# Attention by block-diagonal products: another order of the columns, and layernorm scales formed from the raw half moments

## The edit

The columns of `xbd` go from 64 + 4 columns, each with a stride of four words, to five runs of 16 contiguous words: four head slots, and a fifth run in which 4 of 16 columns hold ones for the sums and 12 hold nothing. So a product has 80 columns in place of 68, and x is read in its own order, without the copy `xp` whose channels were reordered. The masks of a chunk are two operations of 128x1024 in place of four of 128x512; a chunk's two reciprocals are one. VectorE no longer aggregates moments: it forms the negated sum and the difference of the means of the two halves that the statistics hold, and GpSimd forms the variance from them and the raw half sums of squares.

```diff
-MW = SLOT_C + HS
+MW = SLOT_C + HC
...
-    x_blk = xp.rearrange("(h u) (b j) c -> h (u b) j c", h=HALVES, j=J)
+    x_blk = x.rearrange("(h u) (b j) c -> h (u b) j c", h=HALVES, j=J)
...
-        xbd = sb("xbd", [P, 2, CB + 1, MW, NG])
-        am = sb("am", [P, 2, NG, CB, 2, J])
+        xbd = sb("xbd", [P, 2, CB + 1, HS + 1, NG, HC])
+        am = sb("am", [P, 2, CB * NG, 2, J])
...
-                    sp.dma_start(xbd[32 * k:32 * k + 32, q, :, HC * k:HC * k + HC, :].rearrange("p b r g -> p b (r g)"),
+                    sp.dma_start(xbd[32 * k:32 * k + 32, q, :, k].rearrange("p b g r -> p b (g r)"),
...
-            def scales(n, q, mv_, rstd_, shift_, k, lo, hi):
-                w = hi - lo
-                nc.gpsimd.tensor_tensor(rstd_[:, q, lo:hi], mv_[:, q, lo:hi, 1], eps[:, 0:w], ALU.add).then_inc(s[f"var{k}_ok"], 1)
-                nc.gpsimd.tensor_tensor(shift_[:, q, lo:hi], zero[:, 0:w], mv_[:, q, lo:hi, 0], ALU.subtract).then_inc(s[f"var{k}_ok"], 1)
-                po.wait_ge(s[f"var{k}_ok"], n * 2 + 2)
-                nc.gpsimd.tensor_tensor(rstd_[:, q, lo:hi], rstd_[:, q, lo:hi], neg_half[:, 0:w], ALU.pow).then_inc(s[f"dev{k}_ok"], 1)
+            def scales(n, q, total_, apart_, by, rstd_, shift_, k, lo, hi):
+                part = slice(lo, hi)
+                nc.gpsimd.tensor_tensor(apart_[:, q, part], apart_[:, q, part], apart_[:, q, part], ALU.mult).then_inc(s[f"var{k}_ok"], 1)
+                nc.gpsimd.tensor_scalar(by[:, q, part], total_[:, q, part, 1], -1.0 / 64, 4 * EPS, ALU.mult, ALU.add).then_inc(s[f"var{k}_ok"], 1)
+                po.wait_ge(s[f"var{k}_ok"], n * 3 + 2)
+                nc.gpsimd.tensor_tensor(by[:, q, part], by[:, q, part], apart_[:, q, part], ALU.add).then_inc(s[f"var{k}_ok"], 1)
+                po.wait_ge(s[f"var{k}_ok"], n * 3 + 3)
+                nc.gpsimd.tensor_tensor(by[:, q, part], by[:, q, part], neg_half[:, 0:hi - lo], ALU.pow).then_inc(s[f"dev{k}_ok"], 1)
                 po.wait_ge(s[f"dev{k}_ok"], n + 1)
-                nc.gpsimd.tensor_tensor(shift_[:, q, lo:hi], shift_[:, q, lo:hi], rstd_[:, q, lo:hi], ALU.mult).then_inc(s[f"norm{k}_ok"], 1)
+                nc.gpsimd.tensor_tensor(rstd_[:, q, part], by[:, q, part], by[:, q, part], ALU.add).then_inc(s[f"norm{k}_ok"], 1)
+                nc.gpsimd.tensor_tensor(shift_[:, q, part], total_[:, q, part, 0], by[:, q, part], ALU.mult).then_inc(s[f"norm{k}_ok"], 1)
...
+            def joined(st_, total_, apart_, q, part, ok):
+                nc.vector.scalar_tensor_tensor(total_[:, q, part], st_[:, q, part, 1:3], -1.0, st_[:, q, part, 4:6],
+                                               ALU.mult, ALU.subtract).then_inc(s[ok], 1)
+                nc.vector.tensor_tensor(apart_[:, q, part], st_[:, q, part, 1], st_[:, q, part, 4], ALU.subtract).then_inc(s[ok], 1)
...
-                for g in range(NG):
+                H = CB // 2 * NG
+                for t in range(2):
                     nc.vector.tensor_tensor(
-                        am[:, q, g],
-                        probs[:, bass.ds(i * CB, CB), g, None, :].to_broadcast([P, CB, 2, J]),
-                        mask[:, None].to_broadcast([P, CB, 2, J]), ALU.mult).then_inc(s["am_ok"], 1)
+                        am[:, q, t * H:(t + 1) * H],
+                        probs[:, bass.ds(i * CB + t * (CB // 2), CB // 2)].rearrange("p b g j -> p (b g) j")[:, :, None, :].to_broadcast([P, H, 2, J]),
+                        mask[:, None].to_broadcast([P, H, 2, J]), ALU.mult).then_inc(s["am_ok"], 1)
...
-                    nc.vector.reciprocal(rs[:, t].rearrange("p (k g) -> p g k", g=NG),
-                                         pv[:, :, SLOT_C:MW]).then_inc(s["rs_ok"], 1)
-                    ve.wait_ge(s["rs_ok"], m + 1)
+                nc.vector.reciprocal(rs[:].rearrange("p t (k g) -> p t g k", g=NG), den).then_inc(s["rs_ok"], 1)
...
-                    wait_apart(ve, s["ve_passed"], s["st2_ok"], m + 1)
-                    nc.vector.bn_aggr(mv2[:, q, t], st2[:, q, t]).then_inc(s["mv2_ok"], 1)
...
             def product_step(h, i):
                 at(h, i + 1, masked)
                 at(h, i - 1, divided)
+                if 0 <= i - 1 < NCH + 2:
+                    joined23(h, i - 1)
                 at(h, i - 2, moments3)
...
+                pe.wait_ge(s["am_ok"], n * 2 + t + 1)
                 for g in range(NG):
-                    pe.wait_ge(s["am_ok"], n * NG + g + 1)
...
-                                                   am[:, q, g, e, side], xbd[:, q, e + side, :, g],
+                                                   am[:, q, e * NG + g, side], xbd[:, q, e + side, :, g, :],
```

More of the change, by code:

```diff
@@ L48, in wait_apart, with build_program @@
     eng.sem_inc(passed, 1)
-def build_program(nc, x, xp, wd, gw, wsh, wdn, we, out):
+def build_program(nc, x, wd, gw, wsh, wdn, we, out):
     first_d = nc.dram_tensor("first_stores", [8, P, 4], F32).ap()
@@ L83, in build_program @@
         sh = Shared(nc, sems, split, turned, ynt_d, shgate, pb)
-        attention(nc, x, xp, wd, gw, wsh, wdn, split, raw, rows, sems, turned, sh, xn_d, yn_d, ynt_d, x2_d, ident, ones, neg_half, eps, logits, top, banks, pb)
+        attention(nc, x, wd, gw, wsh, wdn, split, raw, rows, sems, turned, sh, xn_d, yn_d, ynt_d, x2_d, ident, ones, neg_half, eps, logits, top, banks, pb)
         work = Area(ctx, nc, "work", 3 * 8192)
@@ L164, in skewed, with attention @@
         step(i, i % 2)
-def attention(nc, x, xp, wd, gw, wsh, wdn, split, raw, rows, sems, turned, sh, xn_d, yn_d, ynt_d, x2_d, ident, ones, neg_half, eps, logits, top, banks, pb):
-    x_blk = xp.rearrange("(h u) (b j) c -> h (u b) j c", h=HALVES, j=J)
+def attention(nc, x, wd, gw, wsh, wdn, split, raw, rows, sems, turned, sh, xn_d, yn_d, ynt_d, x2_d, ident, ones, neg_half, eps, logits, top, banks, pb):
+    x_blk = x.rearrange("(h u) (b j) c -> h (u b) j c", h=HALVES, j=J)
     x_nat = x.rearrange("a (n p) c -> (a n) p c", p=P)
@@ L185, in attention @@
         st = sb("st", [P, 2, 2, 6])
-        mv = sb("mv", [P, 2, 2, 2])
+        total = sb("total", [P, 2, 2, 2])
+        apart = sb("apart", [P, 2, 2])
+        spread_by = sb("spread_by", [P, 2, 2])
         rstd = sb("rstd", [P, 2, 2])
@@ L197, in attention @@
         av = sb("av", [P, 2, 2, C])
-        st2 = sb("st2", [P, 2, 2, 6])
-        mv2 = sb("mv2", [P, 2, 4, 2])
+        st2 = sb("st2", [P, 2, 4, 6])
+        total2 = sb("total2", [P, 2, 4, 2])
+        apart2 = sb("apart2", [P, 2, 4])
+        spread_by2 = sb("spread_by2", [P, 2, 4])
         rstd2 = sb("rstd2", [P, 2, 4])
@@ L202, in attention @@
         x2 = sb("x2", [P, 2, 2, C])
-        st3 = sb("st3", [P, 2, 2, 6])
         yn = sb("yn", [P, 2, 2, C])
@@ L211, in attention @@
         graw, draw = raw
-        zero = sb("zero", [P, C])
         names = """ve_passed sp_passed w_in0 w_in1 w_hi w_lo zeros consts ident_ok places_ok gw_in padded
-            x_in0 x_in1 st_ok mv_ok var_ok dev_ok norm_ok xn_ok xn_out0 xn_out1
+            x_in0 x_in1 st_ok sum_ok var_ok dev_ok norm_ok xn_ok xn_out0 xn_out1
             psx_full xth_ok xtl_ok psl_full mx_ok sub_ok exp_ok pse_full probs_ok
-            xs_in0 xs_in1 am_ok pso_full rs_ok av_ok st2_ok mv2_ok var2_ok dev2_ok norm2_ok
-            z_ok xr_in0 xr_in1 x2_ok st3_ok mv3_ok yn_ok psy_full ynt_ok psg_full lg_ok
+            xs_in0 xs_in1 am_ok pso_full rs_ok av_ok st2_ok sum2_ok  var2_ok dev2_ok norm2_ok
+            z_ok xr_in0 xr_in1 x2_ok st3_ok yn_ok psy_full ynt_ok psg_full lg_ok
             x2_out0 x2_out1 yn_out0 yn_out1 ynt_out0 ynt_out1 ynt_first0 ynt_first1 g_in g_hi""".split()
@@ L222, in attention @@
         psx_pair, psl_pair, pse_pair = pb[0], (banks[:, 1:3], banks[:, 3:5]), banks[:, 5:7]
+        pso_pair = banks[:, 0:2], banks[:, 2:4]
         pso, psy = (pb[0:2], pb[2:4]), (pb[7][:, 0:C], pb[7][:, C:2 * C])
@@ L300, in taps_step @@
                     for a in range(BATCH):
-                        sp.dma_start(xn_d[a, 0], zero[0:J, 0:C]).then_inc(s["padded"], 16)
+                        sp.dma_start(xn_d[a, 0], av[0:J, 0, 0]).then_inc(s["padded"], 16)
             def product_step(h, i):
@@ L321, in _ @@
         def _(po):
-            nc.gpsimd.memset(zero[:], 0.0).then_inc(s["zeros"], 1)
+            nc.gpsimd.memset(av[0:J, 0, 0], 0.0).then_inc(s["zeros"], 1)
             nc.gpsimd.memset(neg_half[:], -0.5).then_inc(s["consts"], 1)
-            nc.gpsimd.memset(eps[:], EPS).then_inc(s["consts"], 1)
             nc.gpsimd.memset(ident[:], 0.0).then_inc(s["consts"], 1)
             po.wait_ge(s["zeros"], 1)
-            po.wait_ge(s["consts"], 3)
+            po.wait_ge(s["consts"], 2)
             nc.gpsimd.affine_select(out=ident[:], in_=ident[:], compare_op=ALU.not_equal, fill=1.0, base=0,
@@ L339, in places @@
                     nc.gpsimd.iota(top.iota[:], pattern=[[-1, E]], base=E, channel_multiplier=0).then_inc(s["consts"], 1)
+                    nc.gpsimd.memset(eps[:], EPS).then_inc(s["consts"], 1)
```

(69 more changed lines are left out.)

## The program it belongs to

```python
def _layernorm(x, eps=1e-05):
    m, v = jnp.mean(x, -1, keepdims=True), jnp.var(x, -1, keepdims=True)
    return (x - m) / jnp.sqrt(v + eps)

xn = _layernorm(x)
w = softmax((xn @ w_lin.T).reshape(B, T, 16, 31))          # 31 weights per token and head
out[b, t, h] = sum over k of w[b, t, h, k] * xn[b, t - 30 + k, h]   # 16 channels per head, zeros ahead of t = 0
x = x + _layernorm(out)
x = x + _layernorm(ffn(_layernorm(x)))                      # 16 experts, top 2, and a shared expert
```

## The kernel as it stood

| | |
|---|---|
| median of 3 runs | 1023.7 us (1021.46 to 1030.9) |
| the profiled execution's own time, its span | 1028.7 us, 1026.9 us |
| busy, share of the span | PE 92%, PEld 81%, DVE 82%, ACT 51%, POOL 55% |
| products L660, first and last start | 90.6 and 363.2 us |
| first products of two chunks that follow each other late in the first half | 154.81 and 160.63 us |

### Profiler output for the unedited kernel

How to read it: one execution, slowest core, us unless ns; L and a number is a source line. 1 busy time by engine, 2 the same in 40 slices (tenths; PEclk the granted TensorE clock), 3 DMA queues, 4 the chain that set the end, 5 groups by cost and what they waited for, 6 DMA issues and landing times.

```text
span 1026.9 us, 26709 instructions
## 1 busy us (share of the span) xinstructions
PE 948.8 (92%) x9256; PEld 836.0 (81%) x9256; DVE 841.0 (82%) x2182; ACT 525.1 (51%) x1213; POOL 563.0 (55%) x811
## 2 busy tenths in 40 slices
PE   4997899799789978899999999999999999999995
PEld 3786788687678866678888889999999888888884
DVE  4997998788799866888888578888888688888888
ACT  4893345678334444434333555555555355445552
POOL 3451555622055440047887466666564388786774
PEclk9998999899899969999999999999999999999998
DMA  5633578733268851022231375565667546755654
GB/s 156 183 114 72 168 218 257 238 114 114 67 172 217 250 183 65 22 81 88 88 90 60 95 176 173 180 176 178 178 178 160 189 132 223 224 179 184 188 176 154
DMA packets 155809, 158.16 MB, mean 154 GB/s; under 512 B 52528, under 2 KB 135600, under 8 KB 155696
## 3 DMA queue, kind: packets, MB, share of 16 engines
q1 hardware_dynamic: 137648, 113.98, 36.2%
q0 software_dynamic: 13056, 35.67, 13.2%
q10 hardware_dynamic: 4992, 6.95, 2.3%
HBM read 91.90 MB, written 64.63 MB: 152 GB/s over the span
## 4 chain that ended last, share of the span: by engine, by line
PE 35%; DVE 18%; ACT 4%; issue 2%; DMA 1%; POOL 1%; SPq 0%; DVEq 0%; POOLq 0%; ACTq 0%
PE bank L1244 11%; PE bank L781 10%; PE bank L797 5%; PE bank L1260 5%; PE bank L1229 3%; DVE hf L761 3%; DVE hl L767 2%; DVE in_blk L1065 2%; ACT hh L744 2%; DVE in_blk L1064 2%; PE bank L1253 1%; DVE cx L1490 1%; DVE el L1072 1%; DVE cff L1442 1%; DVE cff L1447 1%
## 5 line engine op out<-in xcount | busy, mean ns | idle before, releaser
L836 POOL DMA_INDIRECT xg<-yn_scratch,ids x144 | 137.7, 956 | 87.8 <-PE bank L1229 68.0
L1381 POOL DMA_INDIRECT cy<-expert_rows,slots x128 | 140.2, 1095 | 57.3 <-issue 37.3
L781 PE MATMUL bank<-yh,gh 128*128 128x512 f32 x352 | 141.8, 403 | 11.5 <-DVE hf L761 11.5
L744 ACT ACTIVATE hh<-hf 128x512 fp32r<-128x512 f32 x96 | 60.7, 633 | 177.6 <-DVE hf L761 177.6
L660 PE MATMUL bank<-xbd,am 128*32 128x68 f32 x4096 | 138.3, 304 | 13.4 <-DMA xbd<-xn_scratch 8.1
L781 PE MATMUL bank<-yh,gl 128*128 128x512 f32 x352 | 141.6, 402 | 0.0
L781 PE MATMUL bank<-yl,gh 128*128 128x512 f32 x352 | 140.3, 399 | 0.0
L660 PEld LDWEIGHTS bank<-xbd,am 128*32 128x32 f32 x4096 | 122.9, 130 | 21.0 <-issue 10.0
L938 POOL TENSOR_SCALAR in_row<-col,row_f 128x128 bf16<-128x128 bf16 x128 | 92.8, 741 | 77.4 <-DVE row_f L1049 49.9
L797 PE MATMUL bank<-dh,hh 128*128 128x256 f32 x384 | 108.8, 289 | 3.0 <-DVE hh L767 2.7
L797 PE MATMUL bank<-dl,hh 128*128 128x256 f32 x384 | 105.7, 280 | 0.0
(11 more groups left out here) (185 smaller groups left out, 2623.8 us busy)
## 6 DMA issues: line engine op xcount, KB each, us to landing
expert_rows<-yo SPq DMA_DIRECT2D x144, 128.0 KB
xbd<-xn_scratch SPq DMA_DIRECT2D x128, 72.0 KB, 2.4
xt<-xp SPq DMA_DIRECT2D x32, 256.0 KB, 2.9
xn_scratch<-xn SPq DMA_DIRECT2D x64, 128.0 KB, 2.8
xr<-x SPq DMA_DIRECT2D x32, 256.0 KB, 3.7
x_scratch<-x SPq DMA_DIRECT2D x32, 256.0 KB, 3.7
yn_scratch<-yn SPq DMA_DIRECT2D x32, 256.0 KB, 3.7
ynt_scratch<-ynt SPq DMA_DIRECT2D x32, 256.0 KB, 4.6
```

The source lines that it names most:

```text
L744: self.nc.scalar.activation(self.hh[0:f, g], self.hf[0:f, k], ACT.Copy).then_inc(self.s["hh_ok"], 1)
L781: ins = self.nc.tensor.matmul(self.pb[2 * k + half][:], w[:, c, col:col + P], y[:, n % 2, c, :], start=(j == 0), stop=(j == 5))
L836: return nc.gpsimd.indirect_dma_start(out=to, out_offset=None, in_=yn_d.rearrange("n p c -> (n p) c"), in_offset=bass.IndirectOffsetOnAxis ...
L1381: nc.gpsimd.indirect_dma_start(out=y[:, r, t, j], out_offset=None, in_=yg_d, in_offset=bass.IndirectOffsetOnAxis(ap=slots[:, 2 * unit + t, ...
```

## On the chip

Change in run time: +4.5%.

The kernel became slower: 1072.2 us median of 4 runs (1069.25 to 1074.55) against 1025.4 us of the kernel before in the same comparison, a ratio of 1.045 with a 95% interval of 1.039 to 1.051. The profiled execution took 1070.2 us, its span is 1068.4 us, 41.5 us more than before. The products of the attention, which started between 90.6 and 363.2 us, now start between 91.9 and 404.9 us: this part of the kernel, which holds the two product stretches and the taps of the second half between them, grew by 40.4 of the 41.5 us.

What follows compares the result with a forecast made beforehand. VectorE was taken to bound the early chunks of the product stretches, TensorE the late ones: 1023.7 - 6 (early chunks) + 2 (80 columns), about 1020 us. Predicted 1019 us, range 1005 to 1032.

Steps and rivals of the forecast that it cites:

- GpSimd's chain: Before the square root in the product stretches: grows by about 0.3 us beside its power of 1018 ns.
- The limit: Product stretches: VectorE holds early chunks, before the router's work joins (19.31 of 20 us); TensorE the later (20.00).
- VectorE's saving: Per chunk of the product stretches: masks 0.15 us, one reciprocal of 248 ns, aggregations 0.3 us; together about 0.65 us.
- The columns: Late chunks: 80 columns for 68 add 1 ns a product, 128 ns a chunk, 2 us over two stretches.
- the strongest way to a slower kernel: Products paced by columns: up to 39.8 ns each, late chunks 0.77 us longer; 1035 us; slower-by-over-1% chance 0.18.
- its way to a faster kernel: If the former four-word stride slowed the read: 30 ns a product, about 1010 us; faster-by-over-1% chance 0.32.

## Looking back

### Why the prediction was wrong

**The cause.** The change cost 47 us (1025.4 to 1072.2) because GpSimd's scales went from 2.07 to 4.06 us a chunk, and they lie in a closed loop that sets the pace of the product stretches: scales (GpSimd), two passes of ScalarE, residual (GpSimd), next scales. The loop went from 5.80 to 7.76 us a chunk. Eleven such steps in each of the two halves took 64.1 and 67.2 us before and 85.4 and 85.8 us after: 39.8 of the 41.5 us by which the profiled executions differ. (Twenty-two times 1.96 us would be 43 us; in the second half of the kernel before, two steps had already taken 7.99 and 6.75 us.) With the old variance put back, and all else of the change kept, the kernel took 1023.7 us, as before (ratio 0.998, interval 0.995 to 1.000). In the six kernels the loop is the scales and 3.70 to 3.73 us more: with scales of 2.00, 2.07, 2.29, 2.47, 3.11 and 4.06 us it took 5.71, 5.80, 5.99, 6.20, 6.81 and 7.76 us.

**Why the scales doubled.** Not by their number. A mask multiplication on VectorE, which reads two tiles of SBUF, holds an operation of GpSimd that starts beside it until it ends. In the kernel before, the power started 0.32 us ahead of the masks and only one short multiplication fell beside them. The new variance has one more dependent operation ahead of the power, and VectorE reaches the masks earlier, since it no longer aggregates there; so an addition of 128x4 values took 1.13 us in place of 0.20, and the power 1.87 us in place of 1.02. With the masks moved behind VectorE's division and its sums and differences of the half moments, all operations the same, these were 0.20 and 1.02 us and the kernel took 1030.2 us: 42 of the 47 us. The remainder fits the longer chain, which adds 0.2 us to the loop (5.99 against 5.80 us), some 4 us over 22 steps; no run shows it apart. With four masks of half the size the addition took 0.60 us and the kernel 1048.8 us; with masks of a quarter, the rest of the masking left out, 0.33 and 1027.0 us in one run. The hold follows the length of one mask.

The page "SBUF — State Buffer" of the Trainium skill, section "Who interferes with whom", says that a VectorE instruction with two SBUF inputs contends with a GpSimd instruction that reads SBUF. By that rule the masks are the operations that hold GpSimd and the statistics, with one input, are not. This case's traces agree: with the masks moved, the scales ran beside the statistics, the reciprocal and the division at 0.20 us an operation, and the power at 1.02 us, as in the kernel before.

**The step that failed: GpSimd's chain.** The prediction let the part ahead of the square root (the power) grow by 0.3 us a chunk. From the first of the scales to the start of the power it went from 0.42 to 1.76 us, and the power itself grew by 0.85 us; the whole chain grew by 1.99 us. For the operations alone the 0.3 us was near: with the masks out of the way the power started 0.84 us after the first operation, 0.42 us later than before. (The whole chain then was only 0.2 us longer, 2.29 against 2.07, because its last multiplication was no longer held.) What was missed is that durations of small GpSimd operations are not fixed; the trace before showed it already, with the same last multiplication of scales at 0.55 us beside a mask and 0.20 us elsewhere. The prediction did see that ScalarE's pass and the residual hang on the scales with little slack, and kept 0.2 us of the saving back for it; it did not follow them round to the next scales.

**The limit was misread.** The prediction called VectorE the limit of the early chunks and TensorE that of the late ones, from busy shares of 19.31 and 20.00 of 20 us. They were full, but the loop of GpSimd and ScalarE took just as long, 5.80 us a chunk, and its engines show only 62% and 28% busy in 100 to 120 us, for each waits for the other. So relief of VectorE and TensorE could give nothing. With the old variance and all the rest of the change, VectorE's work in a chunk is 5.47 us in place of 5.80 and TensorE's products are cheaper; the loop is 5.71 us, and the time is the old one. One step of that kernel (start:end, length, then busy us of TensorE, its weight loads, VectorE, ScalarE and GpSimd, then the granted clock):

```profile
155.95:161.66 5.71, 4.22 (x143) 3.65 (x142) 5.31 (x13) 2.87 (x8) 3.21 (x7) 1.00 0.88 255
```

TensorE is busy for 4.22 of 5.71 us, at a granted clock of 1.00, where it had been full, and the step is as long as before but for 0.09 us.

**VectorE's saving was right in size, in part by luck.** About 0.65 us a chunk was forecast (0.15 for the masks, 0.25 for a reciprocal and 0.3 for the aggregations, which add up to 0.70). A chunk without its waits now takes 7.76 - 2.47 - 0.18 = 5.11 us, where it was dense at 5.80: 0.69 us less. By the spacing of VectorE's operations in the two traces the parts are about 0.13, 0.20 and 0.42 us, so two that were too high made up for one that was too low. All of it went into VectorE's wait for the residual.

**The columns went the other way.** The prediction gave 1 ns more for a product of 80 columns in place of 68, and as the strongest way to a slower kernel 39.8 ns. In fact 64 products took 2.19 us before and 1.31 us after, both at a granted clock of 1.00:

```profile
154.81 2.19 PE L660 MATMUL bank<-xbd,am 128*32 128x68 f32 x64
...
167.01 1.31 PE L669 MATMUL bank<-xbd,am 128*32 128x80 f32 x64
```

That is 34 against 20 ns for each, though there are more columns. The step that failed there was to read 33.8 ns, near the load's 30.0, as a pace set by the weight load. The loads had only kept step with slow products: beside 64 products in 1.31 us the loads took 1.13 us in place of 1.9. The weights are read in runs of 32 as before and the columns are more, so the former stride of the moving rows is the likeliest cost that is left; it is argued, not shown. The prediction had named this stride as its way to a faster kernel, with 30 ns a product and about 1010 us: the pace went that way, and further, but the time did not follow, since TensorE did not set the chunk.

The page "Advanced Engine Details and Errata" of the Trainium skill, section "SBUF Cachelines", states lines of 16 bytes in SBUF and a penalty where each access goes to another line. A stride of four float32 words is such a case; the traces agree in direction (34 to 20 ns), and no run here changed the stride alone.

TensorE's lower clock, 0.70 in 140 to 160 us, is not the cause: TensorE was busy in 13.96 of these 20 us, the loop's step was 7.77 us where the products ran at a granted clock of 0.50 (from 159.25 us) and 7.76 us where they ran at 1.00 (from 167.02 us), and the kernel with the old variance has the same products in the old time.

### What to carry to other kernels

Before an operation is moved to GpSimd, see what VectorE does at that moment: beside the masks, two-input operations of VectorE on SBUF, an addition of 0.2 us took until the mask that ran was over, 1.13 us. Look for closed loops between two half-idle engines, by following one chunk from an operation to its next occurrence; here the loop's length was the chunk's in every kernel, from 5.71 to 7.76 us, and no busy share showed it. Where such a hold can't be avoided, order VectorE's step so that its long two-input operations fall while GpSimd waits: that alone was worth 42 us here. Look then for what they fall beside instead, for a GpSimd operation of 128x256 values that started first held a mask just as well.

### What the runs showed of the hardware

- The hold goes both ways. In the changed kernel VectorE's masks were never held (1206 to 1226 ns in all 64 cases), but its subtraction of 128x4 values took 0.71 us in place of 0.16 where it met the residual, 128x256 values on GpSimd. In the kernel before, two masks of 512 that began while a residual ran took 1.23 and 1.24 us in place of 0.68; with the masks moved, four of 1024 took 1.75 us in place of 1.22. The longest stand last of the three durations (shortest, median, longest, in ns), first of the kernel before, then of the one with the masks moved:

```profile
L448 DVE TENSOR_TENSOR am<-probs,mask x128: 657/683/1240, 89.7 to 355.2; 128x512 f32<-128x512 f32 x128
...
L464 DVE TENSOR_TENSOR am<-probs,mask x64: 1215/1218/1755, 90.1 to 356.7; 128x1024 f32<-128x1024 f32 x64
```

- GpSimd's power of 128x4 values held no mask: in the kernel before it began 0.32 us ahead of four masks of 512 and ran 1.02 us, and each of them took 0.66 to 0.69 us, where the median is 0.68.
- A held operation goes on at the end of the one mask that runs, even where the next mask follows at once: in the changed kernel the addition ended about 0.06 us after the first mask, while VectorE was in the second.
- Products of 32 columns of weights, four column groups in turn, run at 20 ns each with 80 columns in contiguous runs, at a granted clock of 1.00, and at 34 ns with 68 columns at a stride of four words.
